# A state-space stage whose weights' low parts move from GpSimd to VectorE, with a later turn of one tile and early loads for the stage behind it

**Trace summary.** One profiled execution on the slowest core, in us unless ns is written; L12 is line 12 of the kernel. 1 busy time (PEld: TensorE's weight loads), 2 busy tenths in 40 slices (PEclk: granted clock), 3 DMA queues, 4 the chain that ended last, 5 costly groups with the idle time before them and its releaser, 6 DMA issues. The chain is left out here.

```text
span 1858.1 us, 26524 instructions
## 1 busy us (share of the span) xinstructions
PE 1716.1 (92%) x9912; PEld 1189.7 (64%) x9912; DVE 1280.1 (69%) x1367; ACT 1039.7 (56%) x1662; POOL 492.1 (26%) x336
## 2 busy tenths in 40 slices
PE   6878899999999998799999689999999999899998
PEld 5753333444444444588887467877878777688886
DVE  5869999999999998443443776677667766243343
ACT  4468998899888875342222545545445554432221
POOL 5653211111001110450110635135034043540110
PEclk9989999999999999899999797999999998899999
DMA  3872231122411300421110500100101100521110
GB/s 109 230 227 64 51 84 46 47 52 76 124 30 35 95 10 29 142 86 68 68 54 15 184 15 7 52 1 24 46 1 35 35 7 30 196 77 46 68 46 23
DMA packets 62218, 122.39 MB, mean 66 GB/s; under 512 B 10896, under 2 KB 11024, under 8 KB 61968
## 3 DMA queue, kind: packets, MB, share of 16 engines
q1 hardware_dynamic: 62096, 120.73, 21.5%
HBM read 93.19 MB, written 27.39 MB: 65 GB/s over the span
## 5 line engine op out<-in xcount | busy, mean ns | idle before, releaser
L691 DVE TENSOR_TENSOR at_sums<-at_sums,at_probs 128x2048 f32<-128x2048 f32 x224 | 541.3, 2416 | 21.2 <-DVE at_sums L691 0.9
L657 ACT ACTIVATE at_probs<-at_lg 128x1024 f32<-128x1024 f32 x431 | 419.5, 1038 | 52.5 <-PE at_lg L773 45.5
L773 PE MATMUL at_lg<-q_stack,k_stack 128*128 128x512 f32 x1024 | 306.6, 419 | 36.6 <-ACT at_probs L657 25.4
L773 PEld LDWEIGHTS at_lg<-q_stack,k_stack 128*128 128x128 f32 x1024 | 175.9, 190 | 211.4 <-ACT at_probs L657 145.6
L1136 PE MATMUL f_gu_ps<-f_u_hi,f_gu_hi 128*128 128x512 f32 x704 | 280.7, 399 | 8.0 <-ACT f_gu_hi L1014 5.2
L1136 PE MATMUL f_gu_ps<-f_u_lo,f_gu_hi 128*128 128x512 f32 x704 | 280.4, 398 | 0.0
L784 PE MATMUL at_pv<-at_probs,v_all 128*32 128x512 f32 x2048 | 246.0, 598 | 0.0
L1075 DVE SCALAR_TENSOR_TENSOR f_h<-f_gu_ps,f_scale,f_act_g 128x512 f32<-128x512 f32 x88 | 66.0, 750 | 206.0 <-ACT f_act_g L1023 205.8
L1023 ACT ACTIVATE f_act_g<-f_gu_ps,f_scale 128x512 f32<-128x512 f32 x88 | 60.5, 688 | 208.4 <-PE f_gu_ps L1136 208.2
L606 POOL TENSOR_TENSOR at_enc<-at_pv_sb,at_inverse 128x512 f32<-128x512 f32 x15 | 41.1, 2741 | 467.1 <-DMA at_inverse<-den_inverse 467.1
L1136 PEld LDWEIGHTS f_gu_ps<-f_u_hi,f_gu_hi 128*128 128x128 f32 x704 | 133.8, 190 | 41.8 <-issue 7.4
(11 more groups left out here) (226 smaller groups left out, 3030.7 us busy)
## 6 DMA issues: line engine op xcount, KB each, us to landing
q_stack<-qk_turned SPq DMA_DIRECT2D x64, 256.0 KB, 5.8
stage<-w_ffn SPq DMA_DIRECT2D x11, 768.0 KB, 7.9
f_stage<-w_ffn SPq DMA_DIRECT2D x11, 512.0 KB, 3.8
qk_turned<-qkv_rot_hi SPq DMA_DIRECT2D x4, 1280.0 KB, 4.9
qk_turned<-qkv_rot_lo SPq DMA_DIRECT2D x4, 1280.0 KB, 8.7
stage<-w_ffn SPq DMA_DIRECT2D x9, 512.0 KB, 3.8
qkv_x<-x SPq DMA_DIRECT2D x16, 256.0 KB, 4.6
k_stack<-qk_turned SPq DMA_DIRECT2D x16, 256.0 KB, 5.5
```

The lines of the kernel that those rows point to most:

```text
L657: act.activation(wide, lg[:, low:high + 1, :].rearrange("p h t -> p (h t)"), ACT.Exp, scale=SCALE).then_inc(exp_done, 1)
L691: dve.tensor_tensor(acc[:, :], first, probs[:, k % RING, :], ALU.add).then_inc(added, 1)
L773: last = pe.matmul(lg[:, bank, :], k_stack[:, u % KV_HEADS, s * P:(s + 1) * P], q_stack[u % 2][:, 2 * half + h, :], start=True, stop=True)
```

**Starting point.**

- median of three runs: 1859.14 us
- profiled execution, its own time: 1860.19 us
- its span in the profile: 1858.1 us
- TensorE matmul busy: 1716.1 us (92%)
- VectorE busy: 1280.1 us (69%)
- ScalarE busy: 1039.7 us (56%)
- GpSimd busy: 492.1 us (26%)
- mean granted TensorE clock: 0.961 of full speed
- first product of the state-space stage: at 1037.08 us
- first transposes of the last stage: at 1587.96 us

**Task.**

```python
x = x + attention(layernorm(x))       # 2048 tokens x 512
x = x + ffn(layernorm(x))
x = x + ssm(layernorm(x))
x = x + ffn(layernorm(x))             # the same weights again

def ssm(h):
    zxbcdt = einsum('bld,di->bli', h, W_in)        # 512 -> 1024 gate, 1056 conv, 16 dt
    gate, xBC, dt = split(zxbcdt)
    conv = conv_b + sum(xpad[:, k:k + l, :] * conv_w[:, k] for k in range(4))
    x, B, C = split(silu(conv))                    # x: 16 heads of 64; B, C: 16 states
    dt = softplus(dt + dt_bias)
    # for each token: h = h * exp(-dt * exp(A_log)) + (dt * x) B;  y = h C
    y = (y + D_skip * x) * silu(gate)
    y = y * rsqrt(mean(y * y) + 1e-5) * norm_w
    return einsum('bld,do->blo', y, W_out)         # 1024 -> 512

def ffn(h):                                        # 512 -> 1408 -> 512
    return (silu(h @ gate_w.T * gate_s) * (h @ up_w.T * up_s)) @ down_w.T * down_s
```

**Patch.** VectorE instead of GpSimd makes the low parts of the 13 weight pieces: four ahead of the first block's first convolution, the others between its later steps. ScalarE's order of two fills and two SiLUs changes, and on TensorE the sixth tile is turned after a gate product, and the first segment's sums come after another. The staging buffer of the first feed-forward stage stays allocated; some buffers of the state-space stage lie in it, and once they are no longer needed, in its last block, two tiles of `f2`'s weights are loaded into it.

```diff
         past = sb("past", [P, CONV_TILES, TAPS - 1])
-        bc = sb("bc", [P, BLOCK])
-        c_rows = sb("c_rows", [P, BLOCK])
+        room = shared[:, :, :].rearrange("p k n -> p (k n)")
+        bc, c_rows = room[:, 0:BLOCK], room[:, BLOCK:2 * BLOCK]
...
+                        if c == TILES - 2:
+
+                            sp.wait_ge(tail_b_made, TILES + PRIME)
+                            sp.wait_ge(grown_c_made, TILES + PRIME)
+                            sp.wait_ge(mix_made, PARTS * TILES + PRIME)
+                            sp.wait_ge(across_done, TILES + PRIME)
+                            sp.wait_ge(state_decayed, TILES + PRIME)
+                            for n in range(2):
+                                sp.dma_start(shared[:, n, :], w_next[n]).then_inc(next_in[n], 16)
                         store(c, k)
...
                 pool.wait_ge(consts_in, 32)
-                for n, (a, size) in enumerate(pieces):
-                    pool.wait_ge(w_hi_made, n + 1)
-                    pool.tensor_tensor(w_lo[:, a:a + size], stage[n % STAGES][:, 0:size],
-                                       w_hi[:, a:a + size].bitcast(F32), ALU.subtract).then_inc(w_split, 1)
-
...
-                             (fill, 7), (fill, 8), (silu, 6), (store_tok, 6), (silu, 7), (open_gate, (2, 1)),
-                             (silu, 8), (open_gate, (3, 0)), (store_tok, 7), (open_gate, (3, 1)), (store_tok, 8)]
+                             (fill, 7), (silu, 6), (fill, 8), (open_gate, (2, 1)), (silu, 7), (store_tok, 6),
+                             (open_gate, (3, 0)), (silu, 8), (store_tok, 7), (open_gate, (3, 1)), (store_tok, 8)]
...
+                def w_low(n):
+                    a, size = pieces[n]
+                    dve.wait_ge(w_hi_made, n + 1)
+                    dve.tensor_tensor(w_lo[:, a:a + size], stage[n % STAGES][:, 0:size],
+                                      w_hi[:, a:a + size].bitcast(F32), ALU.subtract).then_inc(w_split, 1)
...
                 for b in range(BLOCKS):
-                    convolve(b, 0)
-                    convolve(b, 1)
-                    spread_c(b)
-                    convolve(b, 2)
...
+                    if b == 0:
+                        for n in range(4):
+                            w_low(n)
+                    first = iter(range(4, len(pieces)) if b == 0 else ())
+                    for step, n in ((convolve, 0), (convolve, 1), (spread_c, None), (convolve, 2), (log_terms, None),
+                                    (mask_cb, None), (convolve, 3), (time_steps, None), (convolve, 4),
+                                    (normalize, None), (convolve, 5), (convolve, 6), (apply_norm, None),
+                                    (convolve, 7), (convolve, 8)):
...
+                        if step in (convolve, spread_c):
+                            for k in itertools.islice(first, 1 + (step == convolve and n >= 4)):
+                                w_low(k)
...
                     convolved(b, 7)
                     convolved(b, 8)
+                    gate_half(b, 2, 1)
                     rows(b, 6)
-                    gate_half(b, 2, 1)
-                    segment(b, 0, 0)
                     decays(b)
                     gate_half(b, 3, 0)
+                    segment(b, 0, 0)
                     rows(b, 7)
...
         build_ffn(nc, new_sem, "f2", after[2], out, w_ffn, ffn_scales, down_scale, ident, neg_half,
-                  low_any, stage=None, loaded=0, x_next=x_next, is_last=True)
+                  low_any, stage=stage, loaded=2, x_next=x_next, is_last=True)
```

More of the change, by code:

```diff
@@ L9 @@
+import itertools
 from contextlib import ExitStack
@@ L1188, in _, with build_ssm @@
                 either(whole)
-def build_ssm(nc, new_sem, x_in, x_out, w_all, conv, per_head, norm_w, ident, neg_half, x_next):
+def build_ssm(nc, new_sem, x_in, x_out, w_all, conv, per_head, norm_w, ident, neg_half, x_next, w_next, shared):
     T, C = x_in.shape
@@ L1267, in build_ssm @@
         past = sb("past", [P, CONV_TILES, TAPS - 1])
-        bc = sb("bc", [P, BLOCK])
-        c_rows = sb("c_rows", [P, BLOCK])
+        room = shared[:, :, :].rearrange("p k n -> p (k n)")
+        bc, c_rows = room[:, 0:BLOCK], room[:, BLOCK:2 * BLOCK]
         x_tok = sb("x_tok", [P, J, INNER])
-        bc_tok = sb("bc_tok", [P, J, P])
+        bc_tok = room[:, 2 * BLOCK:3 * BLOCK].rearrange("p (j c) -> p j c", c=P)
         small = [sb(f"dt_{n}", [P, J, SSM_HEADS]) for n in range(9)]
@@ L1277, in build_ssm @@
         la_lo = sb("la_lo", [P, J, SSM_HEADS], F32R)
-        cb = sb("cb", [P, J, P])
+        cb = room[:, 3 * BLOCK:4 * BLOCK].rearrange("p (j c) -> p j c", c=P)
         dtx = sb("dtx", [P, INNER])
@@ L1286, in build_ssm @@
         tail_b = sb("tail_b", [P, SSM_HEADS, 32])
-        growing = sb("growing", [P, 2, PART * P])
+        growing = room[:, 4 * BLOCK:6 * BLOCK].rearrange("p (k n) -> p k n", k=2)
         grown, grown_c = [growing[:, k, :].rearrange("p (h t) -> p h t", t=P) for k in range(2)]
@@ L1391, in build_ssm @@
         y_stored = [sem(f"y_stored{k}") for k in range(2)]
+        next_in = [sem(f"next_in{k}") for k in range(2)]
         def prime(engine, name):
@@ L1470, in _ @@
                 for k in range(2):
+                    sp.wait_ge(next_in[k], 16)
                     sp.wait_ge(y_stored[k], 16 * BLOCKS * J // 2)
@@ L1906, in _ @@
                 for b in range(BLOCKS):
-                    convolve(b, 0)
-                    convolve(b, 1)
-                    spread_c(b)
-                    convolve(b, 2)
[L1911 to L1921, removed]
+                    if b == 0:
[6 more added lines that the diff above has]
+                                    (convolve, 7), (convolve, 8)):
+                        if step in (normalize, apply_norm):
+                            step(b + 1)
+                        elif n is None:
+                            step(b)
+                        else:
+                            step(b, n)
+                        if step in (convolve, spread_c):
+                            for k in itertools.islice(first, 1 + (step == convolve and n >= 4)):
+                                w_low(k)
                     scale_x(b, 0)
@@ L2265, in _ @@
                 dve.memset(neg_half[:, :], -0.5)
+        stage = ctx.enter_context(nc.sbuf_tensor("stage", [P, 2, w_ffn.shape[2]], F32))
         with ExitStack() as passing:
@@ L2273, in own_sem @@
                 return own[-1]
-            stage = passing.enter_context(nc.sbuf_tensor("stage", [P, 2, w_ffn.shape[2]], F32))
             with ExitStack() as attention:
@@ L2318, in _ @@
                         pool.sem_clear(s)
-        build_ssm(nc, new_sem, after[1], after[2], w_ssm, conv, per_head, norm_w, ident, neg_half, x_next)
+        build_ssm(nc, new_sem, after[1], after[2], w_ssm, conv, per_head, norm_w, ident, neg_half, x_next,
+                  w_ffn, stage)
         build_ffn(nc, new_sem, "f2", after[2], out, w_ffn, ffn_scales, down_scale, ident, neg_half,
-                  low_any, stage=None, loaded=0, x_next=x_next, is_last=True)
+                  low_any, stage=stage, loaded=2, x_next=x_next, is_last=True)
 def kernel(**inputs):
```

**Effect.** Run time stayed within half a per cent, down by 0.33%.

Over 18 launches of each kernel the changed one took 1853.3 us (1846.69 to 1863.22), the one before 1859.89 us (1855.65 to 1864.49): a ratio of 0.9967, 95% interval 0.9954 to 0.9979, so about 6.1 us less, between 3.9 and 8.6. The forecast was 10.5 us less and 1849 us. The profiled launches span 1858.1 and 1851.7 us.

What follows compares the result with a forecast made beforehand. VectorE, not TensorE, was taken to pace the state-space stage's first block. 1859.1 us less 6 (first block), 4 (turning the sixth tile later) and 0.5 (last stage's weights) gave 1848.6; expected 1849 us, range 1841 to 1856.

Steps and rivals of the forecast that it cites:

- contention between GpSimd and VectorE: First block: VectorE operations overlapping GpSimd's low-part subtractions (2.4 to 2.8 us each) run two to six times longer; change removes this.
- the stretch from the first convolution to the normalization: First block, VectorE: about 42 us instead of 52.4, with nine low parts costing 11 us included; 10 us less.
- a later first convolution: First block: four low parts ahead of the first convolution, behind waits for rates' exponentials and first fill, start it 4 us later.
- the term for the new orders: Each of four blocks: turning the sixth tile after a gate product saves TensorE 1 us, 4 us in all.
- The wait named: TensorE's wait for the sixth tile's SiLU, about 1.3 us in the first block, removed by turning it after a gate product.
- early loads of the last stage's weights: Last stage: two weight tiles loaded early hide a ScalarE wait, 3.4 us in three, but save 0.5 us at most.

**Why the prediction was right in direction and in range, and too large.**

The forecast was 1849 us, 10.5 less than before; the kernel measured 1853.3 us, 6.1 us less by the ratio of the launches (3.9 to 8.6). The stage in question works in four blocks of 512 tokens. A block has a projection half, in which TensorE multiplies by the weights, and a recursion half, which runs through the tokens and makes the output; in the first block, which also prepares the weights, the first half ends where VectorE makes the first scaled tile of the recursion.

**The main cause of the gain is that the first block got shorter, by 6.3 us, and the larger part of that is VectorE's relief from GpSimd.** With the low parts moved to VectorE and nothing else changed, the kernel was 5.2 us faster (1.7 to 8.6), and the first block was 3.0 and 4.7 us shorter in two traces. With the new orders of TensorE and ScalarE alone (above all the sixth tile turned after a gate product) it was 3.4 us faster (1.1 to 5.4), and the first block 1.4 us shorter in one trace. The two intervals overlap, so that the one part is larger than the other rests on the traces of the first block.

The mechanism was the one named, contention between GpSimd and VectorE: with GpSimd put back to 13 subtractions that nobody waits for, beside VectorE's own, the stretch from the first convolution to the normalization of the next block's input grew from 44.4 to 56.9 us and the kernel was 7.8 us slower than the one before, some 14 us slower than the changed one. The Trainium skill, "Trainium Architecture — The Big Picture", section "What this means for kernel authors", says that of the engines only VectorE and GpSimd contend for SBUF, by an exclusive lock on a port pair and not by sharing bandwidth. The trace of the kernel before agrees in that VectorE's copies of 32x512, 0.42 us alone, took 2.57 us at most beside GpSimd's operations of 2.4 to 2.8 us, as if each had waited for one.

**The sizes in the first block were off, and that their sum came near is partly luck.** The forecast took 10 us off the stretch from the first convolution to the normalization, put 4 us on for a later first convolution, and called the net 6 us. The stretch shrank by 8 us, and the first convolution began 5.1 us later, counted from the stage's first transposes (16.4 against 11.3). So at the normalization only 2.8 us were gained. Most of the rest of the 6.3 us came behind it, where VectorE waits for ScalarE's copy of a turned tile before it makes the first scaled tile: 4.8 us in place of 7.6. That wait was 4.8 us with the new orders alone too, and 7.6 and 7.3 us with the low parts alone, so it is the orders' doing, for which 1 us had been reckoned in this block. The late start is paid in full: with the first low part made ahead of the wait for the rates' exponentials, the first block's first half took 71.5 us instead of 74.8.

**The step that failed is the term for the new orders, "at 1 us in each of four blocks that is 4 us".** The wait named, TensorE's for the sixth tile's SiLU, did vanish, 1.3 us in each later block. But the gain of a stretch was taken for a gain of the kernel, with nothing put down for the clock. Each later projection half became 2.4 us shorter, 7.3 us over three blocks in the means of four traces each: about 4 us of it the waits, and the rest clock, as these halves had 8 us less at half speed. The recursion halves behind them, in which TensorE is busy throughout, had 16 us more at half speed and became 8.5 us longer; in the second and third block they were granted 0.84 to 0.90 with the new order and 0.93 to 0.96 in three traces of four with the old one. So in the traces the three later blocks gave nothing where 3 us had been forecast: they are 1.2 us longer in the mean, with sums that differ by as much as 7 us between traces of one order.

That these halves differ in length by the clock is shown: length times granted clock is 45 to 46 us in each of the second and third blocks' recursion halves. The Trainium skill, "TensorE: Matmul & The Clock Gate", section "What's actually happening", has TensorE at either 1.2 or 2.4 GHz according to its recent activity. The trace agrees on the two levels, with 0.50 of full speed for some 14 us in the longest of these halves; it doesn't show why the lower one came there, in the midst of nearly full work. Three waits of TensorE of half a microsecond stood ahead of it, but two of them stand in the kernel before as well, with the clock at full speed behind them.

That the new order brings the long low spells is supported, by four traces that have one and four that have none, but not shown. One of the four with the old order has recursion halves of 150.1 us as well, and the launches don't show a net loss: the mean granted clock was 0.961 over 12 launches with the new orders alone and 0.961 over 28 of the kernel before, where 4 us lost to the clock would be 0.002 less. The 3.4 us of those launches would leave about 2 us of gain for the later blocks, between nothing and 4. How much the orders give there in the mean, and what sets where the clock falls and for how long, stay open.

**The early loads of the last stage's weights seem to have given a little more than forecast**, 1.1 us in the mean (268.5 us in three traces with them, 269.7 in five without) against 0.5. The first tile's load had landed in time before as well; the second tile's high part now follows at once (5.1 us after the stage's first transposes, where it came 7.8 us after them before). The loads were not run by themselves.

The sum that stands in the end, from the traces: 6.3 us for the first block, about 1 us for the loads, and about 1 us lost in the later blocks, which is near the 6.1 us of the launches. Each of these has an uncertainty of a microsecond or more.

**What to carry to other kernels.**

Look for long outliers of VectorE operations with a normal median, and at what GpSimd does at that moment: an elementwise operation moved from GpSimd to a busy VectorE can make VectorE faster, here 1.22 us of own work in place of an operation of 2.4 to 2.8 us that held it up. Follow the gain to the next wait that ends last: here part of it only showed once TensorE's order was changed too. When a wait of TensorE is removed ahead of a stretch in which TensorE is always busy, price the gain only after reading the granted clock of the stretch and of the one behind it, in several launches. And where a kernel's launches spread over 16 us, compare traces by parts between events of the program, not by their spans.

**What the runs showed of the hardware that had not been expected.**

- The same recursion half, with the same instructions but for some nine products more in the last case, took 47.1, 48.5, 50.1, 51.7 or 54.5 us at mean granted clocks of 0.96, 0.93, 0.90, 0.87 and 0.84. The same few values come back in different kernels and launches.
- The clock was at half for 14 us while TensorE was busy 4.00, 3.95 and 4.00 of 4 us in the windows.
- The same short waits of TensorE, 0.5 us each, were followed by that low spell in one trace and by full speed in another.
- The first, unchanged 1031 us of the program varied by 4.4 us from launch to launch.
